# The low half of the rows moves from VectorE to GpSimd, and four instruction orders are laid anew

**Trace summary.** The page is one execution under the profiler, slowest core; times in us unless marked ns, Lnnn a source line. Parts: engine busy times, 40 slices in busy tenths (PEclk is TensorE's granted clock), DMA queues, the critical chain, the costliest instruction groups (busy, mean ns, idle before and its releaser), DMA issues.

```text
span 478.2 us, 15062 instructions; the slowest of 8 cores (475.5 to 478.2 us)
## 1 busy us (share of the span) xinstructions
PE 446.1 (93%) x5290; PEld 374.4 (78%) x5290; DVE 408.0 (85%) x1172; ACT 392.8 (82%) x775; POOL 327.3 (68%) x299
## 2 busy tenths in 40 slices
PE   8888989999999999999999999999999999999766
PEld 7776768888788788788788888878878878877654
DVE  3778889989989989899999998998998999997532
ACT  3636769989999989999989999989999898898740
POOL 5457987856887867887777887776986756747100
PEclk9999999999999999999999999999999999999985
DMA  6722001062001071101161100261100400110000
GB/s 153 203 89 87 25 25 34 23 205 85 23 26 34 24 241 48 39 11 35 45 221 47 47 18 19 71 214 29 45 19 19 135 27 9 46 36 20 29 0 23
DMA packets 20406, 30.24 MB, mean 63 GB/s; under 512 B 2158, under 2 KB 12396, under 8 KB 19692
## 3 DMA queue, kind: packets, MB, share of 16 engines
q1 hardware_dynamic: 19532, 27.70, 18.6%
q10 hardware_dynamic: 800, 1.57, 1.2%
HBM read 18.00 MB, written 0.26 MB: 38 GB/s over the span
## 4 chain that ended last, share of the span: by engine, by line
DVE 34%; issue 22%; POOL 19%; ACT 13%; PE 9%; DVEq 1%; DMA 1%; POOLq 0%; ACTq 0%
POOL rotated L1227 7%; DVE ssq L746 6%; POOL w_lo L1201 6%; POOL rotated L1241 5%; DVE probs L824 3%; DVE top L817 3%; ACT squares L1046 3%; DVE turned L739 3%; ACT L1080 2%; DVE rotated L727 2%; ACT pt L967 2%; POOL probs L1231 2%; ACT qbd L967 2%; DVE X L868 1%; DVE hid L859 1%
## 5 line engine op out<-in xcount | busy, mean ns | idle before, releaser
L1227 POOL TENSOR_TENSOR rotated<-rotated,turned 128x512 f32<-128x512 f32 x96 | 121.1, 1283 | 6.0 <-DVE rotated L727 6.0
L1231 POOL TENSOR_TENSOR probs<-probs,total 128x512 f32<-128x512 f32 x48 | 50.1, 1043 | 99.7 <-DVE total L836 99.7
L1241 POOL TENSOR_TENSOR rotated<-rotated,root_y 128x512 f32<-128x512 f32 x96 | 98.3, 1045 | 6.0 <-DVE root_y L781 5.8
L388 PE MATMUL bank<-w_lo,xs_hi 128*128 128x512 f32 x144 | 67.5, 469 | 2.5 <-DVE rotated L727 1.0
L465 PEld LDWEIGHTS bank<-pt,vring 128*64 128x64 f32 x1536 | 53.7, 139 | 18.9 <-ACT pt L967 16.2
L739 DVE TENSOR_TENSOR turned<-bank,tab 128x512 f32<-128x512 f32 x96 | 65.4, 682 | 2.3 <-ACT squares L1046 2.0
L727 DVE TENSOR_TENSOR rotated<-bank,tab 128x512 f32<-128x512 f32 x96 | 65.9, 689 | 1.2 <-ACT squares L1046 0.9
L746 DVE TENSOR_REDUCE ssq<-squares 128x8 f32<-128x512 f32 x96 | 64.6, 676 | 0.5 <-ACT squares L1046 0.3
L967 ACT ACTIVATE pt<-bank 64x512 f32<-64x512 f32 x96 | 56.6, 590 | 9.7 <-PE bank L447 8.1
L465 PE MATMUL bank<-pt,vring 128*64 128x64 f32 x1536 | 57.3, 227 | 7.0 <-ACT pt L967 7.0
L1046 ACT ACTIVATE squares<-bank 128x512 f32<-128x512 f32 x96 | 57.4, 598 | 6.9 <-PE bank L395 6.6
(11 more groups left out here) (122 smaller groups left out, 894.3 us busy)
## 6 DMA issues: line engine op xcount, KB each, us to landing
vring<-vring SPq DMA_DIRECT2D x48, 192.0 KB, 2.6
raw<-in_wqkv SPq DMA_DIRECT2D x5, 1536.0 KB, 9.8
wo<-in_wo SPq DMA_DIRECT2D x6, 512.0 KB, 6.7
w<-in_w SPq DMA_DIRECT2D x6, 341.0 KB
raw<-in_wqkv ACTq DMA_DIRECT2D x2, 768.0 KB, 9.1
vring<-vring SPq DMA_DIRECT2D x24, 64.0 KB, 2.3
qks<-in_qks SPq DMA_DIRECT2D x6, 128.0 KB, 2.8
w<-in_w SPq DMA_DIRECT2D x6, 128.0 KB
```

What stands on the lines that cost most here:

```text
L388: mm(dst[:], xh, w_lo[:, buf, cols], start=True, stop=False)
L1227: gp.tensor_tensor(x, x, turned[:, n % 2, s, :], ALU.add).then_inc((W.add_q, W.add_k)[s], 1)
L1241: gp.tensor_tensor(x, x, root_y[:, u % 2, first:first + HPC].unsqueeze(2).to_broadcast([128, HPC, DH]), ALU.mult).then_inc((W.norm_q, W.no ...
```

**Old kernel.**

| what | value |
|---|---|
| device time, median of 3 (lowest, highest) | 479.61 us (479.18, 518.32) |
| the profiled execution's own time | 480.11 us |
| its span on the slowest core | 478.2 us |
| granted TensorE clock, mean of that core | 0.980 |
| PE busy | 446.1 us, 93% |
| VectorE (DVE) busy | 408.0 us, 85% |
| ScalarE (ACT) busy | 392.8 us, 82% |
| GpSimd (POOL) busy | 327.3 us, 68% |

**Task.**

```python
x = x + attention(layernorm(x))                  # causal, q and k of width 16
y = layernorm(x)
for i in range(6):
    s = shift_tokens(y)                          # second half of the channels one row later
    q, k, v = split(s @ Wqkv[i])                 # 128 -> 3 * 1024
    q, k = l2norm(q) * q_scale[i], l2norm(k) * k_scale[i]
    q, k = rotary(q), rotary(k)                  # x * cos + rotate_half(x) * sin
    y = softmax(q @ k.T * 8, windowed) @ v @ Wo[i] + y
    h = layernorm(shift_tokens(y)) * g[i] + b[i]
    a, gate = split(h @ W1[i] + b1[i])           # 128 -> 2 * 341
    y = a * gelu(gate) @ W2[i] + b2[i] + y
out = x + y
```

**Modification.** GpSimd gets the subtraction that makes `xs_lo` for units 2 to 23; VectorE keeps it for units 0 and 1. The loops of PE, VectorE, ScalarE and GpSimd are put in another order. Step 0 of `root` waits for the sums of k first and of q last, and `row_root` waits for its input at its first step only. Nothing else is computed, and nothing less.

```diff
--- before.py
+++ after.py
@@ -542,27 +542,22 @@
 
             spin(p_f, ident[:], 14)
             first_rows(1)
-            for i in range(UNITS + 7):
+            for i in range(UNITS + 10):
                 if i == 2:
                     spin(p_f, ident[:], 8)
                 for u in at(i, 2):
                     probs_transposed(CPU * u)
+                for u in at(i, 3):
+                    centred_rows(u)
+                for u in at(i, 2):
                     mask(CPU * u + 1)
-                for u in last_units(i, 7):
-                    finish(u)
-                for u in at(i, 2):
                     scores(CPU * u + 1)
                 for u in at(i, 1):
                     project_high(CPU * u, 2)
-                for u in at(i, 3):
-                    centred_rows(u)
                 if i == 1:
                     spin(p_f, ident[:], 10)
                 for u in at(i, 0):
                     project_high(CPU * u, 1)
-                for u in at(i, 1):
-                    project_low(CPU * u, 2)
-                for u in at(i, 0):
                     project_low(CPU * u, 1)
                 if i == 1:
                     spin(p_f, ident[:], 5)
@@ -573,39 +568,41 @@
                     project_low(CPU * u, 0)
                 for u in at(i, 1):
                     transposes(CPU * u, 0)
-                    mask(CPU * u)
                 for u in at(i, 2):
                     attend(CPU * u)
                 for u in at(i, 1):
-                    transposes(CPU * u + 1, 1)
+                    project_low(CPU * u, 2)
                 if i == 0:
                     spin(p_f, ident[:], 5)
                 for u in at(i, 0):
                     project_high(CPU * u + 1, 1)
                     project_low(CPU * u + 1, 1)
+                for u in at(i, 1):
+                    mask(CPU * u)
+                    scores(CPU * u)
                 for u in at(i, 2):
                     probs_transposed(CPU * u + 1)
-                for u in at(i, 1):
-                    scores(CPU * u)
-                    project_high(CPU * u + 1, 2)
-                for u in at(i, 3):
-                    rows_back(u)
-                for u in at(i, 1):
-                    project_low(CPU * u + 1, 2)
                 for u in at(i, 0):
                     project_high(CPU * u + 1, 0)
                     project_low(CPU * u + 1, 0)
+                for u in last_units(i, 10):
+                    finish(u)
+                for u in at(i, 3):
+                    rows_back(u)
+                for u in at(i, 1):
+                    project_high(CPU * u + 1, 2)
+                    project_low(CPU * u + 1, 2)
+                    transposes(CPU * u + 1, 1)
                 for u in at(i, 2):
                     attend(CPU * u + 1)
+                    out_projection(u, 0)
                 for u in at(i, 3):
                     hidden(u, 0)
                     hidden(u, 1)
+                    hidden(u, 2)
                 for u in at(i, 1):
                     transposes(CPU * u + 1, 0)
-                for u in at(i, 3):
-                    hidden(u, 2)
-                for u in at(i, 2):
-                    out_projection(u, 0)
+                for u in at(i, 2):
                     out_projection(u, 1)
                 for u in at(i, 3):
                     ffn_out(u, 0)
@@ -702,8 +699,6 @@
             def split_rows(u):
 
                 _, b, t = where(u)
-                if u == TPB:
-                    dve.wait_ge(W.x_first, 4)
                 wait(dve, W.xs_hi_ready, u + 1)
                 v.tensor_tensor(xs_lo[:, u % NT, :], shifted(X, b, t), xs_hi[:, u % NT, :].bitcast(F32), ALU.subtract
                                 ).then_inc(W.xs_lo_ready, 1)
@@ -772,8 +767,8 @@
                     wait(dve, W.root_step, STEPS * u + k - (k == 7))
                     if k == 0:
                         wait(dve, W.centred, min(CPU * u + CENTRED_BEFORE, CLOCKS))
+                        wait(dve, W.ssq_k, CPU * u + CPU)
                         wait(dve, W.ssq_q, CPU * u + CPU)
-                        wait(dve, W.ssq_k, CPU * u + CPU)
                         ins = v.tensor_scalar(s, ssq[:, u % 2, 0:width], 1e-24, ROOT_SCALE, ALU.max, ALU.mult)
                     elif k == STEPS - 1:
                         wait(dve, W.norm_q, CPU * (u - 1))
@@ -794,7 +789,8 @@
 
                 s, y, a, z, b, r = (one[:, u % 2, :] for one in (row_s, row_y, row_a, row_z, row_b, row_r))
                 for k in range(first, last):
-                    wait(dve, W.var_in, u + 1)
+                    if k == 1:
+                        wait(dve, W.var_in, u + 1)
                     wait(dve, W.row_step, ROW_STEPS * u + k - 1)
                     if k == 1:
                         ins = v.tensor_scalar(y.bitcast(I32), s.bitcast(I32), -0.5, MAGIC, ALU.mult, ALU.add)
@@ -868,11 +864,6 @@
                 v.scalar_tensor_tensor(X[rows, b, cols], p_v[rows, 0:TILE], vecs[rows, layer, V_B2:V_B2 + 1],
                                        Y[rows, b, cols], ALU.add, ALU.add).then_inc(W.x_next, 1)
 
-            def split_later_rows(u):
-
-                if u >= TPB:
-                    split_rows(u)
-
             def finish(w):
 
                 k = w % NT
@@ -880,82 +871,73 @@
                 v.tensor_tensor(x_tok[:, k, :], x_tok[:, k, :], p_q[:, 128 * k:128 * k + 128], ALU.add
                                 ).then_inc(W.fin_add, 1)
 
-            for i in range(UNITS + 104):
+            for i in range(UNITS + 95):
                 for u in at(i, 2):
                     softmax_inverse(CPU * u)
                 for u in at(i, 1):
-                    root(u, 2, 3)
-                    rotate_cos(CPU * u + 1, 1)
-                    root(u, 3, 6)
+                    root(u, 1, 4)
+                    rotate_sin(CPU * u + 1, 0)
+                for u in last_units(i, 95):
+                    finish(u)
+                for u in at(i, 1):
+                    root(u, 4, 9)
                 for u in at(i, 4):
                     gate(u, 0)
-                for u in at(i, 1):
-                    root(u, 7, 8)
-                    root(u, 6, 7)
-                for u in at(i, 4):
                     gate(u, 1)
                     gate(u, 2)
-                for u in at(i, 1):
-                    root(u, 8, STEPS)
-                    rotate_cos(CPU * u + 1, 0)
                 for u in at(i, 3):
                     add_attention(u, 0)
+                for u in at(i, 1):
+                    root(u, 9, STEPS)
+                for u in at(i, 3):
                     add_attention(u, 1)
                 for u in at(i, 4):
                     add_ffn(u, 1)
                     add_ffn(u, 0)
                 for u in at(i, 1):
-                    rotate_sin(CPU * u + 1, 0)
+                    rotate_cos(CPU * u + 1, 1)
+                    rotate_cos(CPU * u + 1, 0)
                 for u in at(i, 2):
                     softmax_top(CPU * u + 1)
-                for u in at(i, 0):
-                    split_later_rows(u)
+                for u in at(i, 3):
+                    variance(u)
                 for u in at(i, 2):
                     softmax_centre(CPU * u + 1)
+                for u in at(i, 3):
+                    row_root(u, 1, 5)
+                for u in at(i, 2):
                     softmax_total(CPU * u + 1)
+                for u in at(i, 0):
+                    rotate_cos(CPU * u, 1)
+                    rotate_sin(CPU * u, 1)
+                for u in at(i, 3):
+                    row_root(u, 5, 6)
+                for u in at(i, 2):
                     softmax_inverse(CPU * u + 1)
-                for u in at(i, 3):
-                    variance(u)
-                for u in at(i, 0):
-                    rotate_sin(CPU * u, 1)
-                for u in at(i, 3):
-                    row_root(u, 1, 2)
-                for u in at(i, 0):
-                    rotate_cos(CPU * u, 1)
-                for u in at(i, 3):
-                    row_root(u, 2, 4)
-                for u in at(i, 0):
+                for u in at(i, 0):
+                    norms(CPU * u, 1)
+                for u in at(i, 3):
+                    row_root(u, 6, ROW_STEPS + 1)
+                for u in at(i, 0):
+                    rotate_sin(CPU * u, 0)
                     rotate_cos(CPU * u, 0)
-                for u in last_units(i, 104):
-                    finish(u)
-                for u in at(i, 3):
-                    row_root(u, 4, 5)
-                for u in at(i, 0):
-                    rotate_sin(CPU * u, 0)
-                for u in at(i, 3):
-                    row_root(u, 5, 6)
+                    rotate_sin(CPU * u + 1, 1)
+                for u in at(i, 1):
+                    softmax_top(CPU * u)
+                for u in at(i, 0):
+                    norms(CPU * u + 1, 1)
+                for u in at(i, 1):
+                    softmax_centre(CPU * u)
```

(186 more changed lines are left out.)

**Effect.** Run time went down by 2.7%.

The changed kernel takes 466.88 us (median of 4 runs, lowest 465.14) against 479.39 us for the kernel before in the same runs: ratio 0.973, 95% interval 0.971 to 0.975.

The account below looks back on a forecast made before the run. Four queues in fixed order handing work around, VectorE and PE nearest to full, were taken to set the period. 0.5 us a unit over 22 units is 11 us: 479.6 - 11 = 468.6 us; predicted 468.5, range 459 to 480.

Parts of the forecast that it names:

- Moving the low part off VectorE gives its 0.38 us back: VectorE, each later unit: making xs_lo on GpSimd instead takes 0.38 us off VectorE, for about 0.45 us on GpSimd.
- Variance and four row root steps between them: VectorE, between softmax_centre and softmax_total: these steps should mostly remove the 0.8 us a unit wait for the exponents.
- PE gives less, half a microsecond a unit: PE has 0.50 us of idle a unit, perhaps as much again around its waits; 0.5 us a unit was taken.
- both stay: Start and end of the kernel: the prologue and the tail were to stay as they are.
- PE's waits for pt and f_x may move rather than vanish: PE's loader: its waits of 0.8 us a unit for pt and 0.5 for f_x may only move.
- The way to the other side: GpSimd: xs_lo behind the first norm waits for X and xs_hi, delaying later work; 0.3 us more a unit, 486 us.

**Why the prediction was right in its time and wrong in several of its terms.**

The forecast was 468.5 us, and the median of the changed kernel's four runs was 466.9 us. That the two lie so close is in part luck: a term that gave nothing, one that was too small and one that was missing nearly cancel. Point by point:

- **The main cause.** The gain comes from the new orders and the move together, and its core is that VectorE no longer stands still for the softmax's exponents. Before, a ring set the period: X on VectorE; on ScalarE the high part of the rows, a copy of the transposed probabilities, a table load (1.28 us) and the exponents; then the softmax sum on VectorE and 14.5 us back to X, of which VectorE is busy 13.9. VectorE waited 0.84 us in each turn. The new order lays four small steps of the row root into that wait, the wait is gone, and a unit takes 16.50 and 16.63 us in place of 17.39. With just that one place of VectorE's order put back, the kernel took 480.5 us, period 17.3 us.
- **What the limit is now** is argued and not shown. In the middle of the kernel PE's record is full (200.10 of 200.10 us). But with 0.40 us of spare work a unit on VectorE it was just as full while a unit took 16.60 and 16.80 us, so the record hides short waits. PE is the likely limit, since most of these 0.40 us did not show in the time, and VectorE stands close behind it with 0.5 us of idle time a unit.
- **"Moving the low part off VectorE gives its 0.38 us back": this failed.** With the move alone in the old orders the kernel took 476.7 us and its period stayed at 17.39 us; VectorE's wait for the exponents grew from 0.84 to 1.02 us. The low part was work done ahead of a wait. What the run saved, 2.6 us, lies mostly in one unit behind the start.
- **What the move is for.** With the new orders but the low part back on VectorE the kernel took 481.2 us, since that subtraction then took 1.2 us beside a running GpSimd instruction; a spare reduction of 0.40 us at the same place in its stead cost 1.5 us. The new orders have GpSimd busy at that time, so they need the subtraction off VectorE, for the stall and not for VectorE's time. The prediction had the move as a saving of 0.38 us and knew nothing of the stall.
- **"Variance and four row root steps between them": half misread.** The softmax wait did go, as forecast. But the new order has the variance ahead of the centring, so it does not stand in the wait; the four steps alone, about 1.0 us, fill it.
- **"PE gives less, half a microsecond a unit": too small.** The period fell by 17.39 - 16.56 = 0.83 us, and over the 20 periods from unit 3 to unit 23 that is 17 us (core 1 before against core 0 after: 349.6 us and 332.2 us), not 11. I counted PE's idle of 0.50 us, named as much again for what its waits cost beside it, and left that out of the sum. PE's recorded busy time itself fell from 16.90 to 16.50 us for the same 214 matmuls (core 4), so part of what stood as busy was waiting.
- **A term that I didn't have went the other way.** ScalarE's first split of the next weights now comes before the 1.5 MB load has landed, up to 2.3 us on the slowest core. With the load issued ahead of four smaller ones, the kernel took 461.3 us and all cores lay within 1.7 us. So about 5 us were given back. The start also took about 1.6 us longer and the tail 2.4 us less (the same two cores), where I had said that both stay.
- **"PE's waits for pt and f_x may move rather than vanish": they vanished** (8.9 and 5.2 us in 200 us before, no rows of them after on a core that the load doesn't hold up).
- **The way to the other side**, that the subtraction would hold up GpSimd until X is there: it does, 1.2 us a unit (13.9 us in 12 times), and 0.46 us for itself. The 0.3 us a unit feared from it did not come: on core 0 no row of waits names GpSimd.

The table load in the ring can be read beside a page. The Trainium skill, ScalarE: Activation LUTs, "What ACT_TABLE_LOAD costs", gives 1283 ns for the load and a further 1380 ns to drain the engine. The trace agrees with the 1283 ns, the mean of its loads. The drain does not show: a copy ends at 261.32, the load runs from 261.34 to 262.62, and the exponents start at 262.63. The two differ, the measured row decides, and a table switch costs 1.3 us in this kernel.

**What to carry to other kernels.**

Before work is moved off a busy engine, look at what stands behind it in that engine's queue: if the next thing is a wait, the move only lengthens the wait (0.38 us moved, 0.00 us off the period here). Find the ring that has the period as its length, and fill the wait in it or take an idle gap out of it; 0.27 us of ScalarE's idle time at the right place was worth more than 0.38 us of VectorE's work beside the ring, and only both together gave their sum and more (470.5 us). When a queue is packed tighter, look at each core for loads that used to land in time, and issue the one that is needed first, first.

**What was not expected of the hardware.**

- A subtraction of two SBUF tiles of 128x128 on VectorE took 0.28 us with no GpSimd instruction beside it and up to 1.34 us beside one, when it was put back into the new orders; a reduction with one input at the same place kept its 0.40 us. The median of the low part went from 0.38 to 1.22 us. The kernel before has one such case too, 2.42 us in the unit behind the start.
- The same load of 1.5 MB, issued by the same program, held up ScalarE for 6.4 us in all on one core and for 0.8 us on another (cores 4 and 2 of the changed kernel). A kernel that ends with its slowest core pays for the slowest load.
- What stays open: no run shortens PE's own work or its queue, so what now holds the period at 16.5 us is not shown. Filling VectorE's wait in the old orders, with nothing else changed, was not tried, and neither was PE's, ScalarE's or GpSimd's new order by itself; how the gain divides among the four orders is not known.
